# Four attention layers on one core: loops written out, norms two images ahead, one product moved

**Profiler page.** The page is one execution under the profiler, slowest core; times in us unless marked ns, Lnnn a source line. Parts: engine busy times, 40 slices in busy tenths (PEclk is TensorE's granted clock), DMA queues, the critical chain, the costliest instruction groups (busy, mean ns, idle before and its releaser), DMA issues. The chain is left out here.

```text
span 8453.7 us, 163553 instructions
## 1 busy us (share of the span) xinstructions
PE 7140.6 (84%) x56704; PEld 4354.6 (52%) x56704; DVE 4964.6 (59%) x7151; ACT 3849.1 (46%) x7081; POOL 2019.5 (24%) x2406
## 2 busy tenths in 40 slices
PE   3999999999866999479989999997686799999998
PEld 2555555555444656245555555553332455555555
DVE  3655555555444666545555555553878566666665
ACT  1444444444511555324444444443011577777776
POOL 3344334344210000043443443431111000000000
PEclk7999999999977898769899999998666899999999
DMA  7666766766457655567667667663122545455453
GB/s 176 127 131 115 132 131 123 138 118 123 76 166 188 123 115 112 128 132 137 123 123 130 125 121 138 120 126 78 74 77 68 128 118 129 114 124 124 114 129 83
DMA packets 502140, 1026.32 MB, mean 121 GB/s; under 512 B 80616, under 2 KB 276905, under 8 KB 460793
## 3 DMA queue, kind: packets, MB, share of 16 engines
q1 hardware_dynamic: 454198, 932.07, 50.4%
q0 software_dynamic: 47360, 86.53, 6.3%
HBM read 658.36 MB, written 358.93 MB: 120 GB/s over the span
## 5 line engine op out<-in xcount | busy, mean ns | idle before, releaser
L1616 DVE TENSOR_REDUCE a_nmp<-a_S 128x2 f32<-128x1024 f32 x1536 | 1878.4, 1224 | 1294.9 <-PE a_S L1461 1279.0
L1717 ACT ACTIVATE a_PROB<-a_T 128x512 f32<-128x512 f32 x3072 | 1667.8, 595 | 1918.7 <-PE a_T L1440 1778.4
L1310 POOL CAST a_RF<-a_RL 32x512 fp32r<-32x512 f32 x1536 | 1294.9, 843 | 1097.2 <-DVE a_RL L1644 1005.1
L2486 DVE CUSTOM_DVE_ANT_0 a_X<-a_S,a_mask 128x1024 f32<-128x1024 f32 x768 | 909.9, 1222 | 569.7 <-PE a_S L2382 566.2
L1436 PE MATMUL a_T<-a_QW,a_KW 64*128 64x512 f32 x3072 | 810.0, 519 | 283.5 <-ACT a_PROB L1717 206.4
L2527 ACT ACTIVATE a_PROB<-a_T 128x512 f32<-128x512 f32 x1536 | 836.2, 602 | 386.0 <-PE a_T L2396 386.0
L1436 PEld LDWEIGHTS a_T<-a_QW,a_KW 64*128 64x128 f32 x3072 | 313.4, 192 | 1292.2 <-issue 1289.2
L1474 PE MATMUL a_O<-a_PROB,a_V 128*32 128x512 f32 x6144 | 916.9, 672 | 2.5 <-ACT a_PROB L1717 2.5
L2396 PE MATMUL a_T<-a_ident,a_X 128*128 128x128 f32 x6144 | 824.3, 277 | 102.3 <-DVE a_OSB L2503 98.3
L2396 PEld LDWEIGHTS a_T<-a_ident,a_X 128*128 128x128 f32 x6144 | 670.9, 141 | 303.8 <-issue 285.5
L1461 PEld LDWEIGHTS a_S<-a_KV,a_QV 64*128 64x128 f32 x6144 | 660.1, 202 | 123.9
(11 more groups left out here) (179 smaller groups left out, 9120.8 us busy)
## 6 DMA issues: line engine op xcount, KB each, us to landing
a_QV<-a_part_rows SPq DMA_DIRECT2D x384, 256.0 KB, 7.6
a_rel_rows<-a_RF SPq DMA_DIRECT2D x96, 1024.0 KB, 9.3
a_K<-part_rows SPq DMA_DIRECT2D x576, 128.0 KB, 3.8
a_part_rows<-a_part SPq DMA_DIRECT2D x48, 1024.0 KB, 10.9
a_QV<-a_part_rows SPq DMA_DIRECT2D x384, 128.0 KB, 8.1
a_QV<-a_rel_rows SPq DMA_DIRECT2D x384, 128.0 KB, 7.0
a_QW<-a_rel_rows SPq DMA_DIRECT2D x192, 256.0 KB, 9.3
a_mask<-L_mask SPq DMA_DIRECT2D x48, 1024.0 KB, 10.5
```

Of the source, the lines that this page charges most:

```text
L1310: nc.gpsimd.tensor_copy(dst, src).then_inc(permuted, 1)
L1616: nc.vector.tensor_reduce(nmp[:, qh, c, 2 * pr:2 * pr + 2, kh], S[:, pr], AX.X, ALU.max).then_inc(s_done, 1)
L1717: nc.scalar.activation(PROB[:, s % PRING, 2 * pr + sd], T[:, slot(("st", s, pr, sd))], ACT.Exp).then_inc(t_act, 1)
L2486: nc.vector.tensor_tensor_reduce(out=X[:, v % 2, c, g], in0=S[:, sd].rearrange("p a b -> p (a b)"), in1=mask[:, n % 2, g, c], scale=1.0, s ...
```

**Starting point.**

| what | value |
|---|---|
| time, median of 3 runs | 8417.23 us (8416.32 to 8431.45) |
| profiled execution | 8455.42 us, span 8453.7 us |
| busy: PE, DVE, ACT, POOL | 84%, 59%, 46%, 24% of the span |
| TensorE's granted clock, mean | 0.891 |
| window 484 to 569 us (one relative unit) | PE busy 79.81 us, granted clock 0.96, DMA share 0.72 |
| window 569 to 665 us (the next unit) | PE busy 85.92 us, granted clock 0.89, DMA share 0.62 |
| window 665 to 753 us (the one after) | PE busy 82.40 us, granted clock 0.92, DMA share 0.70 |

**Task.**

```python
def norm(v):                       # 32 groups of 6 channels, over all tokens of an image
    g = v.reshape(8, 32, 32, 32, 6)
    m, s = mean(g, (1, 2, 4)), var(g, (1, 2, 4))
    return ((g - m) / sqrt(s + 1e-5)).reshape(v.shape)

# layers 0 and 2 (relative): 12 heads of 16, 1024 queries x 1024 keys
attn = softmax(q * scale @ k.T + rel_h + rel_w)
y = (attn @ v) @ w_proj + b_proj
# layer 1 (window): the same with a 7 x 7 neighbourhood mask and 16 register keys
# layer 3 (rotary): q and k turned by sin and cos, a full mask added to the scores,
#                   and a 5 x 5 depthwise convolution of v added before the last product
y = (softmax(qr @ kr.T + mask) @ v + lepe) @ wo.T + bo
x = x + y                          # the stream
```

**Patch.** It does six things.

- The relative attention writes out all 24 units for VectorE and ScalarE. GpSimd and SyncE keep their loops.
- The norm stage of the relative layers writes only the normalised images. The stream is copied from HBM to HBM by SyncE at the end of the attention's opening, and the bias goes into a row of the output weights that meets a one. ScalarE has nothing to do in that stage. Three slots hold images, loads run two ahead, and the statistics of the next image come before the normalising of this one.
- The window norm loads two images ahead, starts its first statistics before the constants are there, and leaves the stream copies to the attention stage.
- The rotary norm loads two images ahead, starts its first statistics before the constants, issues the stream copies after them, and has the next image's statistics, variance and normalising one piece earlier.
- In the rotary attention the product with the inverse comes between the first and the second maximum of the second pair of scores rather than behind that pair.
- In the rotary norm's stores, one semaphore takes the place of two, and each store waits for the one before.

```diff
# attend_rel, VectorE (ScalarE alike)
-        def bodies(eng, prologue, body, epilogue):
-            prologue()
-            body(0, 0)
-            body(1, 1)
-            with eng.Fori(1, UNITS // 2 - 1) as p:
-                body(2 * p, 0)
-                body(2 * p + 1, 1)
-            body(UNITS - 2, 0)
-            body(UNITS - 1, 1)
-            epilogue()
...
-            bodies(eng, prologue, body, epilogue)
+            prologue()
+            for u in range(UNITS):
+                body(u, u % 2)
+            epilogue()
# attend_rel, SyncE, the end of opening()
+                for b in range(IMAGES):
+                    sp.dma_start(stream[b], x_in[b]).then_inc(copied, 16)
# normalise_block, SyncE
-                sp.dma_start(stream_out[b], ST2[:, slot]).then_inc(stored_st, 16)
...
+            for b in range(IMAGES):
+                if b + 2 < IMAGES:
+                    x_is_loaded(sp, b)
+                    need(sp, xn_ready, 2 * b)
+                    alone(sp)
+                    sp.dma_start(X[:, (b + 2) % SLOTS], x_in[b + 2]).then_inc(x_loaded[b % 2], 16)
+                sp.wait_ge(xn_ready, 2 * b + 2)
+                need(sp, stored[b % 2], 16 * (b // 2))
+                alone(sp)
+                sp.dma_start(xn_out[b], XN[:, b % SLOTS]).then_inc(stored[b % 2], 16)
# normalise_block, VectorE
+            statistics(0)
+            for b in range(IMAGES):
+                variance(b)
+                if b + 1 < IMAGES:
+                    statistics(b + 1)
+                normalise(b)
# prepare_win, SyncE
             for b in range(IMAGES):
-                sp.dma_start(stream_out[b], x_in[b]).then_inc(begun, 16)
...
-                if b + 1 < IMAGES:
-                    need(sp, xn_ready, 2 * b)
+                if b + 2 < IMAGES:
+                    x_is_loaded(sp, b)
+                    sp.wait_ge(xn_ready, 2 * b + 2)
                     alone(sp)
-                    sp.dma_start(X[:, (b + 1) % 2], x_in[b + 1]).then_inc(x_loaded, 16)
+                    sp.dma_start(X[:, b % 2], x_in[b + 2]).then_inc(x_loaded[b % 2], 16)
# prepare_win, VectorE
-            eng.wait_ge(consts_loaded, CONSTS)
-            eng.wait_ge(set_up, SETUP)
-            alone(eng)
-            nc.vector.tensor_copy(near_round[:], near_drawn[:]).then_inc(near_rounded, 1)
             statistics(0)
             variance(0)
             normalise(0)
+            eng.wait_ge(consts_loaded, CONSTS)
+            nc.vector.tensor_copy(near_round[:], near_drawn[:]).then_inc(set_up, 1)
# attend_win, SyncE
+                if v == BUFS - 1:
+                    for b in range(IMAGES):
+                        sp.dma_start(stream[b], x_in[b]).then_inc(begun, 16)
# prepare_rot, VectorE
                     if b + 1 < IMAGES:
-                        if i == 2:
+                        if i == 1:
                             statistics(b + 1)
+                        if i == 3:
+                            variance(b + 1)
                         if i == 4:
-                            variance(b + 1)
-                        if i == 5:
                             normalise(b + 1)
# attend_rot, VectorE, in row_max
                                                    op1=ALU.max, accum_out=rmax[:, v % 2, c, g:g + 1]).then_inc(s_done, 1)
+                    if sd == 0 and between is not None:
+                        divide(between)
...
-                    row_max(u + 1, *SCORES[1])
-                if u:
+                    row_max(u + 1, *SCORES[1], between=u - 1 if u else None)
+                else:
                     divide(u - 1)
```

More of the change, by code:

```diff
@@ L50, in need, with normalise_block @@
         alone(eng)
[L54 to L65, removed]
+def normalise_block(nc, sems, name, x_in, xn_out, gavg):
+    SLOTS = 3
     with ExitStack() as ctx:
@@ L72, in sem @@
             return sems.enter_context(nc.semaphore(f"{name}_{n}"))
[L75 to L78, removed]
+        X = sb("x", [HALF, SLOTS, 2, TOKENS])
+        XN = sb("xn", [HALF, SLOTS, 2, TOKENS])
         gavg_sb = sb("gavg", [HALF, HALF])
@@ L88, in normalise_block, with x_is_loaded @@
         rstd = sb("rstd", [HALF, 2])
[L89 to L93, removed]
+        mean_ps = ctx.enter_context(nc.psum_tensor(f"{name}_mean", [P, BANK], F32))
+        x_loaded = [sem(f"x{p}_loaded") for p in range(2)]
+        stored = [sem(f"xn{p}_stored") for p in range(2)]
+        norm = sem("norm")
+        averaged = sem("averaged")
         power_set = sem("power_set")
-        dve = sem("dve")
-        averaged = sem("averaged")
         powered = sem("powered")
         xn_ready = sem("xn_ready")
[L99 to L117, removed]
+        NORM = 10
+        def x_is_loaded(eng, b):
+            eng.wait_ge(x_loaded[b % 2], 16 * (b // 2 + 1 + b % 2))
         block = ctx.enter_context(nc.Block())
@@ L151, in _ @@
-            images(sp, image)
-            sp.wait_ge(stored_xn, 16 * IMAGES)
-            sp.wait_ge(stored_st, 16 * IMAGES)
+            sp.dma_start(X[:, 0], x_in[0]).then_inc(x_loaded[0], 16)
+            sp.dma_start(gavg_sb[:], gavg).then_inc(x_loaded[1], 16)
+            sp.wait_ge(x_loaded[1], 16)
+            alone(sp)
+            sp.dma_start(X[:, 1], x_in[1]).then_inc(x_loaded[1], 16)
+            for b in range(IMAGES):
[6 more added lines that the diff above has]
+                need(sp, stored[b % 2], 16 * (b // 2))
+                alone(sp)
+                sp.dma_start(xn_out[b], XN[:, b % SLOTS]).then_inc(stored[b % 2], 16)
@@ L155, in _, with statistics @@
+            for done in stored:
+                sp.wait_ge(done, 16 * IMAGES // 2)
         @block.vector
         def _(eng):
[L157 to L163, removed]
+            def statistics(b):
+                x_is_loaded(eng, b)
                 for m in range(2):
@@ L165, in image @@
                     for h in range(2):
-                        nc.vector.bn_stats(stats[:, m, h, :], X[:, m, h * BANK:(h + 1) * BANK]).then_inc(dve, 1)
-                eng.wait_ge(dve, base + 4)
+                        nc.vector.bn_stats(stats[:, m, h, :], X[:, b % SLOTS, m, h * BANK:(h + 1) * BANK]).then_inc(norm, 1)
+                eng.wait_ge(norm, NORM * b + 4)
+                for m in range(2):
+                    nc.vector.bn_aggr(mv[:, m, :], stats[:, m, :, :].rearrange("p a b -> p (a b)")).then_inc(norm, 1)
@@ new lines, in statistics, with variance @@
+                eng.wait_ge(norm, NORM * b + 6)
+                nc.vector.tensor_tensor(sq[:], mv[:, :, 0], mv[:, :, 0], ALU.mult).then_inc(norm, 1)
+                nc.vector.tensor_copy(me[:, :, 0], mv[:, :, 0]).then_inc(norm, 1)
+                eng.wait_ge(norm, NORM * b + 8)
+                nc.vector.tensor_tensor(me[:, :, 1], sq[:], mv[:, :, 1], ALU.add).then_inc(norm, 1)
+            def variance(b):
+                need(eng, xn_ready, 2 * b)
+                eng.wait_ge(averaged, b + 1)
+                alone(eng)
+                nc.vector.tensor_copy(gm[:], mean_ps[0:HALF, 0:4].rearrange("p (a b) -> p a b", a=2)).then_inc(norm, 1)
+                eng.wait_ge(norm, NORM * b + 10)
+                nc.vector.tensor_tensor(gsq[:], gm[:, :, 0], gm[:, :, 0], ALU.mult).then_inc(power_set, 1)
+                eng.wait_ge(power_set, 2 * b + 2)
+                need(eng, powered, b)
+                alone(eng)
+                nc.vector.scalar_tensor_tensor(out=var[:], in0=gm[:, :, 1], scalar=GN_EPS, in1=gsq[:],
+                                               op0=ALU.add, op1=ALU.subtract).then_inc(power_set, 1)
@@ L173, in image @@
[L173 to L180, removed]
@@ L191, in image @@
[L191 to L213, removed]
@@ L215, in _ @@
-            images(eng, image)
+                    nc.vector.tensor_scalar(XN[:, b % SLOTS, m], X[:, b % SLOTS, m], gm[:, m, 0:1], rstd[:, m:m + 1],
+                                            ALU.subtract, ALU.mult).then_inc(xn_ready, 1)
+            statistics(0)
[4 more added lines that the diff above has]
+                normalise(b)
         @block.tensor
         def _(pe):
-            pe.wait_ge(loaded_c, 16 * consts)
@@ L221, in image @@
[L221 to L224, removed]
-                                 start=True, stop=True).then_inc(averaged, 1)
[L226 to L229, removed]
-                            for k in range(2):
-                                last = nc.tensor.matmul(ps_v[0:HALF, 2 * m + t, :], wv_sb[:, k, m * HALF:(m + 1) * HALF],
-                                                        XN[:, k, t * BANK:(t + 1) * BANK], start=k == 0, stop=k == 1)
-                    last.then_inc(v_ready, 1)
-                    pe.wait_ge(taps, NT * b + NT)
-                    pe.wait_ge(v_padded, 2 * b + 2)
-                    for m in range(2):
-                        for t in range(2):
-                            for k in range(2):
-                                last = nc.tensor.matmul(ps_v[0:HALF, 2 * m + t, :], wo_sb[:, k, m * HALF:(m + 1) * HALF],
```

(97 more changed lines are left out.)

147 lines of the change are left out of this document (69 added, 78 removed).

**Effect.** Change in run time: -4.5%.

| | before | after |
|---|---|---|
| median | 8424.34 us (8416.32 to 8449.53, 4 runs) | 8055.23 us (8034.4 to 8080.31, 4 runs) |
| ratio | | 0.9554, 95% interval 0.9533 to 0.9575 |
| profiled span | 8453.7 us | 8043.7 us |
| mean granted clock | 0.891 | 0.908 |

The account below looks back on a forecast made before the run. TensorE was taken to bound the four attention stages (84% busy), with the change mainly removing its waits. 120 + 40 + 80 + 35 + 50 = 325 us, less 45 for the clock, gave 280 us gained: 8137 us, range 8040 to 8240.

Parts of the forecast that it names:

- the rotary product: Rotary attention: TensorE's wait for the inverse product, about 98 us over 96 units, ends; half taken for a later second maximum, 50 us.
- the clock: TensorE over the whole kernel: a denser TensorE should be granted a lower clock, so 45 us is taken off the gain.
- the loops: Both relative attentions: straight code removes nine back edges a layer on ScalarE and VectorE, some 120 us gained over both.
- The opposite fear of the forecast: Relative attentions: fetching long straight programs costs each of 48 units an issue gap; clock 0.9, 8500 us; chance of slower 0.04.
- The window norm: Window norm: loads two ahead end VectorE's wait, 65 us over seven images, and some 15 us at the start; 80 us.
- The two relative norms: Norm stages of the relative layers: one store gone, about 20 us each, 40 us, part taken back by the stream copy.
- the rotary norm: Rotary layer's norm: first statistics no longer wait for constants and copies, next image's norm comes earlier; 35 us gained.

**Why the prediction was right, and where its terms were off.**

The forecast was 8137 us, 280 us gained, with a range from 8040 to 8240 us. The time was 8055.23 us, 369 us gained: the right direction and inside the range, 15 us from its lower end, but with a gain a quarter too small. Two steps of the sum were off, the rotary product and the clock, and both made the gain too small.

**The main cause, the largest of three that were shown, is ScalarE's loop in the relative attentions.** The others are the rotary product (89 us by the ratios when it alone was put back) and the window norm's loads (83 us). The kernel before ran 20 of each layer's 24 units on ScalarE in ten rounds of two units. At each of the 18 jumps back ScalarE stood 4.9 to 8.5 us before its next exponential, and TensorE, with nowhere to put more scores, waited for it, 6.81 us at one gap of 8.42. With the loops alone put back for ScalarE and VectorE, the changed kernel took 8201.89 us instead of 8055.23 (127 us more by the ratios, which is a third of the gain), with 18 issue gaps of 172.2 us in all. With the loop put back for VectorE alone nothing was lost (ratio 0.9547 against 0.9554), and with ScalarE alone written out the kernel before gained 115 us. With four units in a round, and so 8 jumps instead of 18, the cost was 60 us. The forecast had priced this at 120 us from the difference between neighbouring units, and that step held. Its addition was a little high: the 18 units with a gap were longer than the ones before them by 62 us in the first layer, where it had said about 75, and by 51 us in the second, 113 in all. It had named both engines; only ScalarE's jump counted.

The timeline shows these gaps as issue time of ScalarE and names no cause. The profile's page does have a row for a DMA queue of the kind instruction, with its packets, its MB and its share. In the kernel before, and then with ScalarE alone written out:

```profile
q14 instruction: 221, 1.80, 0.1%
```

```profile
q14 instruction: 155, 1.27, 0.1%
```

| kernel | packets on that queue | MB |
|---|---|---|
| before, two units in a round on both engines | 221 | 1.80 |
| before, ScalarE written out | 155 | 1.27 |
| changed, both written out | 172 | 1.41 |
| changed, VectorE in rounds of two | 156 | 1.28 |
| changed, both in rounds of two | 230 | 1.88 |
| changed, both in rounds of four | 248 | 2.03 |

ScalarE's loop moves more code than its straight program (66 packets more in the kernel before, 74 in the changed one), and VectorE's loop of two units moves less (16). This fits who paused: ScalarE's code brought in anew at its jumps, and VectorE's not. Which engine each packet was for is not shown.

The Trainium skill has a rule for it, on the page "Runtime: NRT & Kernel Launch", section "Instruction fetch mechanics": fetching runs ahead only in program order, and a jump to code that is no longer held makes the engine wait for a transfer. The traces agree: ScalarE paused at its jumps with two units in a round, and VectorE only with four in a round, 3.6 to 6.9 us at each. The same section has the fetch of a long straight program mostly hidden, and here too the trace agrees: 24 units written out left ScalarE no issue gap at its exponentials, with the DMA engines 68% busy. The opposite fear of the forecast, that straight programs would starve at such a load and bring the time to 8500 us, did not come true.

**The rotary product was sized at half its worth.** TensorE had waited 98.3 us for the product with the inverse, about 1 us in each of the 96 units. The forecast took 50 us: the second maximum would be 0.41 us late and take half back. The stage gained 101.8 us. With the product alone put behind the pair again it took 101 us longer, and TensorE's waits for maxima were 57.9 us with and without, nearly all of them behind another pair. The step failed because it charged a delay without asking who waits for it: in a unit of the changed kernel the late maximum is through at about 7898.2 us, and TensorE's next scores begin at 7898.91 us, 0.7 us later and without a wait. What was on the path was the product, and it now comes about 1.8 us sooner after the first maximum.

**The clock term had the wrong sign.** The forecast took 45 us off because a denser TensorE would be granted less, reading 0.96 and 0.92 for units of 85 and 88 us as a price of density. The windows of the kernel before point the other way: TensorE is busy for 94% of both, and the least dense unit, 96 us long and 90% busy, has the lowest clock, 0.89. The 120 us for the loops also came from the lengths of whole units, so what the clock costs in a long unit was in them already. The mean granted clock rose instead, from 0.891 to 0.908 over the span and from 0.92 to 0.94 in the relative attentions. The windows of the kernel before, round one back edge, show why:

```profile
565.00:570.00 5.00, 3.45 (x32) 2.03 (x28) 2.86 (x3) 1.09 (x2) 0.73 (x2) 1.00 0.96 172
570.00:575.00 5.00, 0.00 (x0) 0.00 (x0) 0.00 (x0) 0.00 (x0) 0.03 (x1) 0.94 0.59 123
575.00:580.00 5.00, 3.96 (x13) 2.53 (x14) 1.23 (x1) 2.65 (x5) 0.00 (x0) 0.50 1.00 209
580.00:585.00 5.00, 5.00 (x21) 1.94 (x19) 1.91 (x2) 1.09 (x2) 0.00 (x0) 0.53 1.04 177
585.00:590.00 5.00, 4.79 (x42) 3.06 (x40) 2.74 (x4) 2.17 (x4) 1.85 (x3) 1.00 1.09 173
```

TensorE is idle from 570 to 575 us, and when it starts again its clock is granted at 0.50, the lower of its two levels (1.2 GHz), for some 10 us. The clock fell behind idle time, not under dense work. Taking the gaps out therefore paid twice. With ScalarE alone written out in the kernel before, TensorE's waits for exponentials fell by 101 us (206.4 to 105.7), and its products in the relative attentions took 50 us less (3860 against 3910); with the loops put back in the changed kernel they took 51 us more. From the kernel before to the changed one they took 81 us less (3828), so for the other 30 us no run shows a cause. Not every wait does this: the 94 waits of 1 us in the rotary attention left the granted clock at 0.99 and the products at 1684 us against 1681.

The Trainium skill describes such a pattern on the page "TensorE: Matmul & The Clock Gate", section "HAM oscillation — how this bites in real kernels": a loop that makes TensorE stand in every round pays the slow clock in every round. There the wait is for a transfer and here for exponentials; the trace agrees at the gap shown, with the lower clock behind it and the full clock back at 585 us.

**The window norm was nearly right.** Forecast at 80 us, the stage gained 94.4 us. With the loads alone back at one image ahead it took 87 us longer, of which TensorE's waits for the statistics are 71 us and its slower products (clock 0.79 against 0.86) 17 us. The forecast had counted the waits and not the clock behind them.

**The rest held, by the traces alone.** The two relative norms with their openings gained 18.9 and 18.7 us (20 each had been forecast), and the rotary norm 38.6 us (35). No run undid them one by one. The moved stream copies took a little back, by the trace: the first unit of the first relative attention became 114.4 us long from 106.8, and in the second layer 114.3 from 106.7. The four transfers that bring a_QC are issued 5 us behind the copies there and land after 21.9 to 23.7 us, where they had landed after 3.4 to 3.7, and TensorE waits for them:

```profile
244.81 0.28 PE L1397 MATMUL a_T<-a_QC,a_tab_d 16*32 16x64 f32 x1 [7.82 <-DMA a_QC<-a_whole]
```

Three of the parts were put back one at a time: the loops (166 us by the stages), the product (101 us) and the loads (87 us) make 354 us. The whole change is 410 us by the stages, and the norms, with 18.9 + 18.7 + 38.6 = 76 us by the traces, bring the sum to 430 us. The stages' times from single traces are good to some 25 us: with the product or the loads alone put back, which leaves the relative attentions as they are in the changed kernel, these took 26 and 18 us longer in sum than in the changed kernel's own trace. The loops cost 166 us when put back, where their stages had gained 138. About 15 us of that difference are the copies' cost, which the changed kernel's stages also carry, and the gaps came out longer there in the second layer (172.2 us in all against 128.3); the rest is within the spread of traces.

**What to carry to other kernels.**

A loop on an engine can cost a pause at each jump back, here 4.9 to 13.8 us on ScalarE and none on VectorE until its round had four units, and whether it matters depends on who waits. Look for idle time put down to issue at a fixed distance in the timeline, and write out the program of the engine that TensorE waits for. Price a gap of several microseconds in TensorE at more than its length, since the products behind it can run at the lower clock for a while: here 101 us of waits had 50 us of slower products behind them. When an instruction is moved ahead of another one, ask for both of them who waits and since when; a delay that nobody waits for is free.

**What had not been expected.**

- The pause at a jump back isn't fixed. With both loops put back in the changed kernel the gaps were 5.3 to 8.2 us in the first relative layer and 9.6 to 13.8 us in the second, from the same source; in the kernel before they were 4.9 to 8.5 us in both. What sets the length was not tried.
- VectorE took its jumps at the same units without any loss. With two units in a round it has no issue gap at its maxima, and the instruction queue moved less than for the straight program (156 packets against 172), so its jump is short or free there, though a short pause under its own waits for TensorE is not excluded. With four units in a round it has 8 gaps of 3.6 to 6.9 us, and TensorE waited no longer for the maxima.
- Most units of the changed kernel are about 85 or about 89 us long. The unit from 1153.2 us took 88.7 us, with a wait of TensorE of 2.83 us and a granted clock of 0.92; the one behind it, from 1241.9 us, took 85.5 us, with a wait of 2.59 us and 0.96. Even behind the shorter wait, which ends at 1276.44 us, the clock is low for some microseconds:

```profile
1274.00:1278.00 4.00, 1.56 (x42) 1.59 (x44) 0.12 (x1) 0.55 (x1) 0.00 (x0) 0.97 1.02 224
1278.00:1282.00 4.00, 4.00 (x28) 2.02 (x24) 1.92 (x2) 1.67 (x3) 1.61 (x2) 0.50 0.60 245
1282.00:1286.00 4.00, 4.00 (x56) 3.08 (x54) 1.23 (x1) 1.08 (x2) 3.70 (x6) 0.67 0.24 67
1286.00:1290.00 4.00, 4.00 (x39) 2.44 (x36) 1.93 (x3) 2.29 (x5) 2.04 (x3) 1.00 1.00 170
```

These waits, at the products of the relative tables, grew from 114.1 to 143.7 us with the change, so a part of the gain went back there. With both loops put back they were 110.1 us, and with ScalarE alone written out in the kernel before 136.0, so they grew with the gaps taken out.
